# Four graph convolutions with the layer norm, the weight loads and the count differences moved

### Which function is being tuned?

```python
def transformer_conv(h, src, dst, Wq, bq, Wk, bk, Wv, bv, Ws, bs):
    q, k, v = h @ Wq + bq, h @ Wk + bk, h @ Wv + bv
    logits = sum(q[dst] * k[src], axis=-1) / sqrt(d)
    m = segment_max(logits, dst)
    e = exp(logits - m[dst])
    s = segment_sum(e, dst)
    agg = segment_sum((e / s[dst])[:, None] * v[src], dst)
    return agg + h @ Ws + bs

h = transformer_conv(x, ..., Wq0, bq0, ...)
h = relu(layernorm(h, ln0_g, ln0_b))
for i in range(3):
    hi = transformer_conv(h, ..., Wq[i], ...)
    h = relu(layernorm(hi + h, ln_g[i], ln_b[i]))
x = layernorm(x + h)
```

### What was edited?

- Weights of a convolution go to two sets of buffers kept across the phases. Those of conv 0 are loaded during the node phase, those of conv l+1 during conv l; each phase waits at its end for the loads that it made (12, before 14 at the head).
- At the head the transposes, the q, k and v/s products are cut to PSUM banks, with copies shared by ScalarE and VectorE. The first scores start when k is there; the rest of q and all of v/s are made between the scores of chunks 0 and 1. The k product is 64 columns wide instead of twice 64 copied ones.
- ScalarE copies a chunk's sums (`scalar_sums`) instead of VectorE. `fold` makes one small product for each chunk within the loop.
- The norm is done by chunk in the loop: `join` of chunk c-1 at the end of the body, `finish` of chunk c-2 in the middle of it, with `bn_stats`/`bn_aggr`; GpSimd computes (variance + eps) to the power -0.5. In conv 3 the closing norm follows in the same manner (`settle`).
- The loop of conv 1 to 3 runs its first two chunks and the last five unrolled.
- In conv 0 there are four row buffers instead of three, and the subtraction is done by GpSimd in two halves; the gather of chunk c+1 is issued ahead of the subtraction of chunk c.

```diff
-        for c in range(NC):
-            gather(c)
-
-    def vector_counts(self, dve, c):
-        dve.wait_ge(self.upto_in[c % self.buffers], 16 * (c // self.buffers + 1))
-        dve.wait_ge(self.before_in[c % 2], 16 * (c // 2 + 1))
-        logs = self.logs[c % self.buffers]
-        dve.tensor_tensor(logs[:, 0:N], logs[:, 0:N], self.before[c % 2][:, 0:N], ALU.subtract).then_inc(self.counted, 1)
+        def subtract(c):
+            pool.wait_ge(self.upto_in[c % self.buffers], 16 * (c // self.buffers + 1))
+            pool.wait_ge(self.before_in[c % 2], 16 * (c // 2 + 1))
+            for lo, hi in HALVES:
+                logs = self.logs[c % self.buffers][:, lo:hi]
+                pool.tensor_tensor(logs, logs, self.before[c % 2][:, lo:hi], ALU.subtract).then_inc(self.counted, 1)
+
+        gather(0)
+        for c in range(NC):
+            if c + 1 < NC:
+                gather(c + 1)
+            subtract(c)
+            after(c + 2)
...
+    def scalar_sums(self, act, c, i):
+        lo = P * (i % self.ring)
+        act.wait_ge(self.weighed, c + 1)
+        act.activation(self.sums[:, lo:lo + P], self.pa[:, 7, 0:P], ACT.Copy).then_inc(self.summed, 1)
...
-        sm = Softmax(nc, ph, dram, l, ring=3, buffers=3, unroll=3, ahead=2, counts=(l == 0))
+        sm = Softmax(nc, ph, dram, l, ring=3, buffers=3 if l else 4, unroll=3, ahead=2, counts=(l == 0), whole=False)
...
+            def root(n, i, k=0):
...
+                pool.tensor_scalar(known[:, :], of, LN_EPS, None, ALU.add).then_inc(guarded, 1)
+                pool.wait_ge(guarded, n * 2 + (k - 1) if l == 3 else n)
+                pool.tensor_tensor(to[:, :], known[:, :], power[:, :], ALU.pow).then_inc(last_rooted if k else rooted, 1)
...
+            first(0)
+            pe.wait_ge(k_even, 2)
+            first(1)
+            more_q(1)
+            more_q(2)
...
+            scores(1, 1, 3)
+            for g in (4, 5, 6):
+                vs_product(g)
+            pe.wait_ge(vs_out, NG)
+            pe.sem_inc(read_back, 1)
+
+            def fold(c, i):
+                pe.wait_ge(read_back, c + 1)
...
+                pe.matmul(pa[:, 3, 0:F], sm.sums[:, P * (i % 3):P * (i % 3) + P], sm.fold[:, :], start=True, stop=True).then_inc(sm.folded, 1)
...
                 look(0)
+                if i:
+                    pe.wait_ge(read_back, c)
                 look(1)
...
                 look(2)
                 look(3)
+                if i:
+                    fold(earlier(1), i - 1)
                 apply(4)
...
+            def join(c, i, s):
...
+                s.do(dve.tensor_scalar(den[:, :], sm.parts[:, ds(c * 2, 1)], sm.parts[:, ds(c * 2 + 1, 1)], 1e-30, ALU.add, ALU.max))
+                s.do(dve.reciprocal(den[:, :], den[:, :]))
+                dve.wait_ge(sm.folded, c + 1)
+                s.do(dve.scalar_tensor_tensor(a, pa[:, 3, 0:F], den[:, 0:1], chunk(res, c), ALU.mult, ALU.add))
+                dve.sem_inc(read_back, 1)
+                s.do(dve.bn_stats(stats[:, :], a))
+                dve.sem_inc(halved, 1)
+                dve.bn_aggr(m, stats[:, :]).then_inc(spread_known, 1)
+
+            def finish(c, i, s):
...
+                s.do(dve.scalar_tensor_tensor(a, a, m[:, 0:1], weights["gain"][:, :], ALU.subtract, ALU.mult))
+                dve.wait_ge(rooted, c + 1)
+                s.do(dve.scalar_tensor_tensor(a, a, rstd[i % 3][:, 0:1], weights["offset"][:, :], ALU.mult, ALU.add))
+                if l < 3:
+                    s.mark(dve.tensor_scalar(chunk(keep["h"], c), a, 0.0, None, ALU.max))
+                    return
...
                 sm.vector_odd(dve, c, 5)
+                if i > 1:
+                    finish(earlier(2), i - 2, stage_steps(earlier(2), 0))
                 peak(2)
                 peak(3)
                 if sm.has(c + 2):
                     sm.vector_neg(dve, c + 2, i + 2)
                 logs(1)
-                sm.vector_out(dve, c, i)
-                if l == 0 and sm.has(c + 4):
-                    sm.vector_counts(dve, c + 4)
-
-            sm.loop(dve, body)
-            s = Steps(dve, dv)
-            sm.vector_mean(dve, s, agg)
...
-            norm_vector(dve, s, w, 1, res[:, :, :], agg)
...
+                if i:
+                    join(earlier(1), i - 1, stage_steps(earlier(2), 1))
+                if l == 3 and i > 1:
+                    settle(earlier(2), stage_steps(earlier(2), 2))
```

More of the change, by code:

```diff
@@ L789, in node_phase @@
         pu = ph.ps("pu", [P, 512])
[L790 to L791 removed]
+        loaded, got, joined, turned, copied, mm, acted, dv, rows_in, weighted = (ph.sem(n) for n in (
+            "loaded", "got", "joined", "turned", "copied", "mm", "acted", "dv", "rows_in", "weighted"))
         block = ph.block()
@@ L807, in _ @@
             sp.dma_start(b5[:, :], column(io["L0_gnn_b5"])).then_inc(loaded, 16)
+            load_conv_weights(sp, io, keep["conv"][0], 0, weighted)
+            sp.wait_ge(weighted, 16 * CONV_LOADS)
         @block.gpsimd
@@ L903, in __init__ @@
         assert sorted(by_scalar + by_vector) == list(range(NG)) and by_scalar[-1] == NG - 1
-        assert unroll % ring == 0 and unroll % buffers == 0 and unroll <= 4
+        assert unroll % ring == 0 and (counts or unroll % buffers == 0) and unroll <= 4
         self.logs_d = dram["logs"].rearrange("(c p) s -> c p s", p=P)
@@ L976, in load, with pool_counts @@
                 again(c % n)
-    def pool_counts(self, pool, upto, before):
+    def pool_counts(self, pool, upto, before, after):
         def gather(c):
@@ L1126, in vector_mean, with conv_weights, sb, load_conv_weights @@
         s.mark(dve.tensor_tensor(out, self.flat[:, 0:NC * F].rearrange("p (c f) -> p c f", f=F), spread(self.den[:, :]), ALU.mult))
+def conv_weights(ctx, nc, k):
+    def sb(name, shape):
+        return ctx.enter_context(nc.sbuf_tensor(f"conv{k}_{name}", shape, F32))
+    return {"q": sb("wq", [AUG, 2 * F]), "k": sb("wk", [AUG, F]), "vs": sb("wvs", [AUG, 2 * F]),
+            "gain": sb("gain", [P, F]), "offset": sb("offset", [P, F])}
+CONV_LOADS = 12
+def load_conv_weights(sp, io, w, l, weighted):
+    if l == 0:
+        W = {k: io[f"L1_gnn_W{k}0"] for k in "qkvs"}
+        B = {k: io[f"L1_gnn_b{k}0"] for k in "qkvs"}
+        g_d, b_d = io["L1_gnn_ln0_g"], io["L1_gnn_ln0_b"]
+    else:
+        W = {k: io[f"L1_gnn_W{k}"][l - 1] for k in "qkvs"}
+        B = {k: io[f"L1_gnn_b{k}"][l - 1, :] for k in "qkvs"}
+        g_d, b_d = io["L1_gnn_ln_g"][l - 1, :], io["L1_gnn_ln_b"][l - 1, :]
+    for to, columns in ((w["k"], "k"), (w["q"], "qq"), (w["vs"], "vs")):
+        for n, of in enumerate(columns):
+            sp.dma_start(to[0:F, F * n:F * n + F], W[of]).then_inc(weighted, 16)
+            sp.dma_start(to[F:AUG, F * n:F * n + F], row(B[of])).then_inc(weighted, 16)
+    sp.dma_start(w["gain"][:, :], row(g_d).to_broadcast([P, F])).then_inc(weighted, 16)
+    sp.dma_start(w["offset"][:, :], row(b_d).to_broadcast([P, F])).then_inc(weighted, 16)
@@ L1141, in conv_phase @@
+        rstd = [ph.sb(f"rstd{u}", [P, 1]) for u in range(3)]
+        last_stats, last_moments, last_rstd = ph.sb("last_stats", [P, 6]), ph.sb("last_moments", [P, 2]), ph.sb("last_rstd", [P, 1])
         sm.dv = ph.sem("peak_steps")
@@ new lines, in conv_phase, with loop @@
+        block = ph.block()
+        h = keep["x"] if l == 0 else keep["h"]
+        BANKS = [(SW * b, min(SW, NP - SW * b)) for b in range(NG)]
+        Q_BANK = {0: 7, 1: 4, 2: 5, 3: 6, 4: 7, 5: 4, 6: 5}
+        VS_BANK = (6, 7, 4, 5, 6, 7, 4)
+        def loop(eng, body):
+            if l == 0:
+                for c in range(NC):
+                    body(c, c, lambda back, c=c: c - back)
+                return
+            for c in range(2):
+                body(c, c, lambda back, c=c: c - back)
+            turns = (NC - 5) // 3
+            with eng.Fori(0, turns) as it:
+                for i in range(2, 5):
+                    body(it * 3 + i, i, lambda back, i=i: it * 3 + (i - back))
+            for c in range(3 * turns + 2, NC):
+                body(c, c, lambda back, c=c: c - back)
@@ new lines, in _ @@
+            if l == 0:
+                sm.pool_counts(pool, keep["upto"], keep["upto_before"], lambda c: root(c - 7 + 1, c - 7) if c >= 7 else None)
+                for n in range(NC - 5, NC):
+                    root(n + 1, n)
+            else:
+                pool.reg_mov(turn, 1)
+                root(1, 0)
+                with pool.Fori(0, (NC - 1) // 3):
+                    for i in range(3):
+                        now = pool.snap(turn)
+                        pool.wait_ge(blank, 1)
+                        if l == 3:
+                            root(now, i, 1)
+                        pool.reg_add(turn, turn, 1)
+                        then = pool.snap(turn)
+                        pool.wait_ge(blank, 1)
+                        root(then, i + 1)
+                if l == 3:
+                    root(NC, NC - 1, 1)
@@ L1174, in _ @@
         @block.tensor
```

(159 more changed lines are left out.)

90 lines of the change are left out of this document (49 added, 41 removed).

### Where does the old version spend its time?

The page is one execution under the profiler, slowest core; times in us unless marked ns, Lnnn a source line. Parts: engine busy times, 40 slices in busy tenths (PEclk is TensorE's granted clock), DMA queues, the critical chain, the costliest instruction groups (busy, mean ns, idle before and its releaser), DMA issues. The chain is left out here.

```text
span 4341.2 us, 59280 instructions
## 1 busy us (share of the span) xinstructions
PE 2855.0 (66%) x19390; PEld 2081.3 (48%) x19390; DVE 2925.0 (67%) x4448; ACT 1237.4 (29%) x1942; POOL 1795.8 (41%) x1781
## 2 busy tenths in 40 slices
PE   1455565555533777699699699526676776673597
PEld 1233333333312544466466466315566665573365
DVE  8577777777334888466466466536777877784796
ACT  0111111111202677255255255101111111110384
POOL 6677777777621221000000000067777777762000
PEclk9877777777656889899799799656777777786698
DMA  5466667666404787244144144044656656551252
GB/s 194 95 168 170 175 170 176 169 172 173 92 10 182 304 324 303 77 161 148 60 164 148 46 176 149 1 75 87 116 110 122 115 112 120 114 108 38 90 205 82
DMA packets 736160, 596.76 MB, mean 137 GB/s; under 512 B 485079, under 2 KB 675348, under 8 KB 712524
## 3 DMA queue, kind: packets, MB, share of 16 engines
q1 hardware_dynamic: 462650, 389.91, 31.7%
q0 software_dynamic: 62080, 138.85, 11.3%
q10 hardware_dynamic: 211282, 66.03, 6.3%
HBM read 393.98 MB, written 200.61 MB: 137 GB/s over the span
## 5 line engine op out<-in xcount | busy, mean ns | idle before, releaser
L523 POOL DMA_INDIRECT ms_got_s<-table_src,ms_st_src x782 | 794.1, 1016 | 245.8 <-issue 236.2
L1613 POOL DMA_INDIRECT sh_got_s<-sheaf_src,sh_st_src x782 | 773.7, 989 | 243.3 <-issue 237.7
L1092 DVE CUSTOM_DVE_ANT_0 c_xs<-c_pa,c_logs 128x1024 f32<-128x1024 f32 (+1 forms) x400 | 379.1, 967 | 197.0 <-PE c_pa L1203 117.7
L126 POOL DMA_INDIRECT spread<-dst_tab,first_idx x25 | 24.3, 972 | 1133.2 <-DVEq L100 1125.9
L1036 PE MATMUL c_pa<-c_esT,c_v 128*64 128x128 f32 (+1 forms) x5000 | 400.8, 287 | 87.7 <-DVE c_esT L1106 61.2
L1795 PE MATMUL sh_pin<-ident,sh_term 128*128 128x128 f32 x3200 | 415.8, 297 | 21.9 <-DVEq L1711 21.9
L1795 PEld LDWEIGHTS sh_pin<-ident,sh_term 128*128 128x128 f32 x3200 | 413.5, 214 | 23.1 <-DVEq L1711 23.1
L1036 PEld LDWEIGHTS c_pa<-c_esT,c_v 128*64 128x64 f32 (+1 forms) x5000 | 278.6, 139 | 226.4 <-issue 119.8
L1203 PE MATMUL c_pa<-c_kT,c_q_st 64*128 64x512 f32 (+1 forms) x800 | 344.4, 552 | 43.3 <-DVE c_peaks L1092 27.8
L1018 PE MATMUL c_pa<-ident,c_xs 128*128 128x128 f32 x2500 | 370.6, 287 | 0.0
L653 PE MATMUL ms_pc<-ms_hot_l,ms_hot_x 128*125 128x256 bf16 (+1 forms) x1408 | 204.5, 305 | 199.3 <-DVE ms_hot_l L557 198.8
(11 more groups left out here) (373 smaller groups left out, 4948.0 us busy)
## 6 DMA issues: line engine op xcount, KB each, us to landing
c_logs<-logs SPq DMA_DIRECT2D x75, 1562.5 KB, 6.5
prefix<-ms_sums SPq DMA_DIRECT2D x44, 1792.0 KB
logs<-c_logs SPq DMA_DIRECT2D x25, 1562.5 KB, 7.4
at_logs<-logs SPq DMA_DIRECT2D x25, 1562.5 KB
runs<-ms_out_t ACTq DMA_DIRECT2D x200, 128.0 KB
sh_cont<-cont SPq DMA_DIRECT2D x100, 256.0 KB, 6.6
sums<-sh_out_t ACTq DMA_DIRECT2D x100, 256.0 KB
ms_seq<-in_dst_seq SPq DMA_DIRECT2D x200, 64.1 KB
```

The lines of the kernel that those rows point to most:

```text
L523: pool.indirect_dma_start(got_s[u][:, i, q, :], None, dram["table_src"], bass.IndirectOffsetOnAxis(st_src[u][:, i, q:q + 1].bitcast(U32), ...
L1092: dve.tensor_tensor_reduce(xs[:, lo:lo + m], scores(b, lo, m), logs[:, lo:lo + m], 1.0, -3e38, ALU.add, ALU.max, self.peaks[:, b:b + 1]).t ...
L1613: pool.indirect_dma_start(got_s[r][:, 4 * i + k, :], None, dram["sheaf_src"], bass.IndirectOffsetOnAxis(st_src[u][:, i, k:k + 1].bitcast(U ...
```

### How fast was the old version?

| what | value |
|---|---|
| time before, median of 3 | 4346.35 us |
| profiled execution: its own time, its span | 4343.04 us, 4341.2 us |
| busy: PE, DVE, ACT, POOL | 66%, 67%, 29%, 41% |
| first residual copy from PSUM (L1262), conv 0 and conv 3 | 1360.2 us, 2486.7 us |
| closing residual add (L1312), conv 0 and conv 3 | 1770.2 us, 2751.7 us |
| last stretch of conv 3, 2750 to 2785 us | 35 us, DVE busy 31.71, PE 1.49 |

### Faster or slower?

New time over old: 0.9735, so faster.

The kernel after took 4235.73 us (median of 4 runs, 4229.73 to 4237.72), the kernel before on the same chip 4348.89 us: a ratio of 0.9735, 95% interval 0.9716 to 0.9755. The change is worth about 113 us, where 204 were forecast. The profiled executions span 4341.2 and 4234.8 us, a difference of 106.4 us.

What follows compares the result with a forecast made beforehand. It took TensorE to bound conv 1 to 3, leaving only head and tail to shrink, and GpSimd's buffer waits, then DMA, to bound conv 0; 105 + 14 + 100 - 15 = 204 us gave 4142 us, range 4085 to 4210.

Steps and rivals of the forecast that it cites:

- the last term: Conv 1 to 3: the last stretch of conv 3 was to give about 14 us more.
- 20 and 22 less 6: Conv 1 to 3, each: head gives 20 us, tail falls from some 26 to about 4, folds return 6.
- the folds: Loops of conv 1 to 3: 25 folds return at about 0.25 us each, 6 us a convolution.
- delayed copies: Conv 1 to 3: steps added to VectorE fit its idle 4 us a chunk but delay odd copies, 15 us back.
- the 33 set aside: Loops of conv 1 to 3: costs of 6 us of folds a convolution and 15 us of delayed copies.
- 105 + 14 - 15: Conv 1 to 3: 35 us a convolution, 14 for conv 3's last stretch, less 15 for delayed odd copies.
- a subtraction on GpSimd leaves VectorE: Conv 0's loop: 25 subtractions of 3.42 us leave VectorE; one costs 7 us on GpSimd, about 10 with gathers.
- the term of 100 us for conv 0: Conv 0: at 13 us a chunk the loop saves about 80 us, head and tail 15 to 30.
- the floor of 298 us: Conv 0's loop: DMA is the next floor, 408 us times its share of 0.73.
- GpSimd waits for a buffer: Conv 0: chunk takes 16.3 us as GpSimd waits 146.5 us for peaks, 94.8 for stores; a fourth buffer helps.
- conv 0's head and tail: Ends of conv 0 were to save 15 to 30 us beside the loop's 80.
- The strongest way to slower: All four loops: small steps add 4 us a chunk on TensorE, conv 0 stays at 16 us: 4440 us; slower 0.04.

### Why the prediction missed

The kernel got faster by 113 us and not by the 204 forecast; 4235.73 us lies above the range of 4085 to 4210. The main cause of the gain is the shorter heads (a convolution up to its first transposition of exponentials) and tails (behind its last product with v) of conv 1 to 3, which together became 126.4 us shorter. The main cause of the missing part is that GpSimd's subtraction holds VectorE in conv 0, which became 10.8 us longer instead of about 100 shorter. With the subtraction alone back on VectorE the kernel took 4186.95 us.

- **Right, but for the last term's size: in conv 1 to 3 only head and tail can shrink, about 35 us each and 14 more behind conv 3.** (The terms, 20 and 22 less 6, make 36.) Measured: 38.5 us in conv 1, 41.0 in conv 2, 46.9 in conv 3, so the last gives 6 to 8 more and not 14. The head was forecast to give 20 us and gave 25.1 in conv 1. Putting q and v/s products back ahead of the scores left the time at 4231.29 us, so the order is not the reason. The trace puts most of it down to the absent load wait (6.38 us), the absent waits for whole-width copies (2.93, 2.93 and 3.87 us) and the shorter k product (7.21 to 3.01 us, at a granted clock of 0.78 and 1.00): 16.1 us of waits and 4.2 of the k product are 20.3 of the 25.1 us. No run takes these apart.
- **Right in one term, wrong in the other: the folds (one small product a chunk) return to the loop at 6 us, and delayed copies cost 15 us in all.** With folds and norm behind the loop again, conv 1's loop took 244.2 us against 253.1, which is 8.9 us or 0.36 us a chunk, where 0.25 were forecast. The kernel then took 4275.77 us, so moving the norm into the loop is worth 40 us net. The delayed copies did not show: TensorE stayed busy 253.0 of 253.1 us, and VectorE's added steps fitted in its idle time. The three loops together cost about 27 us against the 33 set aside, and conv 1 to 3 gave 126.4 us where 104 had been forecast (105 + 14 - 15).
- **Wrong: a subtraction on GpSimd leaves VectorE.** The prediction took it off VectorE's time and put nothing in its place, and this is the step that failed in the term of 100 us for conv 0. GpSimd's price was right: two halves take 6.96 us against 3.42 for the whole on VectorE, and I had said 7. But VectorE does not run freely beside it. VectorE's evening of 1,536 log counts, which reads its SBUF tile as both operands, took 6.86 us where it began during the subtraction and ended 1.63 us after GpSimd; on average it took 7.02 us against 1.75 before. That is 5.3 us a chunk, more than the 3.4 saved. In the even part of the loop the chunk went from 15.1 to 18.3 us, and not to 13. (The prediction's 16.3 us are a window of 408 us over 25 chunks, its ends included.) With the subtraction cut to two columns, a chunk took 11.9 us and the kernel 4100.13 us, so the work and its hold together cost 136 us. Conv 0's loop was then 286.5 us long, 79 us shorter than before the change, where about 80 were forecast. The DMA share was 1.01, and 11.9 us a chunk is just the floor of 298 us that the prediction had worked out for DMA. So without the hold the size forecast for conv 0's loop was in reach, though the reason given for it, the buffers, was not the limit.
- **Wrong: conv 0's chunk is long because GpSimd waits for a buffer.** With the subtraction on VectorE, three buffers gave 4184.45 us and four 4186.95, though with three GpSimd again waited 160 of 300 us for a buffer. So I read the 241 us that GpSimd waited in the kernel before as the slack of an engine that was early. What showed it was at hand: VectorE waited only 11.6 us for the gathered rows in that stretch, while it was busy 296 of 360 us and TensorE waited 61.2 us for its copies of transposed exponentials. By these rows VectorE and TensorE handing work to each other set the pace.
- **Sized apart: conv 0's head and tail** were to give 15 to 30 us and gave 39.6; the loop took back 50.4.
- **The strongest way to slower** had two halves. That GpSimd's subtraction would keep conv 0 at 16 us a chunk came near, at 18.3, though by another mechanism; that small steps would put 4 us a chunk on TensorE in all loops did not: 0.36 us in conv 1.

One part stays open. The mean granted clock in conv 0's loop was 0.90 before, 0.81 after and 0.99 with the subtraction cut to two columns, and TensorE's busy time there was 278, 309 and 260 us. No run holds the clock fixed, so how much of the 50.4 us is the hold itself and how much the lower clock that came with it is not shown. With the subtraction back on VectorE the evening took 1.75 us again and the clock over 16 chunks of that loop was 0.85, against 0.79 with it on GpSimd.

The Trainium skill bears on the hold. "SBUF — State Buffer", section "Who interferes with whom", says that a VectorE instruction with two inputs in SBUF contends with a GpSimd instruction that reads SBUF, and that an instruction with at most one SBUF input, outside its two-port modes, does not. Its section "SBUF: two separate sides" says that whichever of the two starts first gets the shared ports for its whole instruction and the other is blocked. The traces agree. The evening (twice the same SBUF tile) went from 1.75 to 7.02 us. A norm step on two SBUF tiles went from 0.28 to 3.19 us when two waits had shifted GpSimd's subtraction beside it. The peak operation with one input in PSUM took 1.22 us in both kernels. Where the evening began first, GpSimd's half took 5.09 us instead of 3.54. In one point the traces show more: an evening that began during GpSimd's first half was let in only after the second in 19 of 20 chunks. Read against the diff, those sections would have moved the chance of conv 0's gain before the kernel ran.

### What carries over to other kernels?

Before moving elementwise work from VectorE to GpSimd, list what VectorE runs at the same time: here its instructions that read two operands in SBUF stood still until GpSimd's instruction ended, and the profile counts that as busy time. Shifting the moment can just pick another victim: with two waits added on GpSimd the evening fell to 2.64 us, a norm step of 0.28 us rose to 3.19, and the kernel gained only 12 us. An engine's long wait for a free buffer is a limit only if the engine that needs its result waits for it: look at that wait first. To get the time of a chunk, go from one start to the next within the even part of the loop: a window that takes in its ends gave 16.3 us here, and the even part 15.1. Where TensorE is full in the loop but idle at the ends, moving norms, loads and copies off the ends pays even though a little of it returns (20 us off a tail for 9 us in the loop).

### What did the runs show of the hardware?

- A held VectorE instruction shows its start at once and a long duration. Its end, less GpSimd's end, was 1.63 us for an operation of 1.75 us, in two different kernels.
- While VectorE is held, GpSimd runs at full pace: in the kernel after, the median half of its subtraction took 3.50 us while VectorE lost 5.3 us a chunk. The hold also goes the other way. In three places an evening had begun before GpSimd's half, and the half took 5.09, 5.09 and 4.23 us instead of about 3.5 (one in the kernel after, two in the one with the shifted subtraction).
- GpSimd's 3.47 us against VectorE's 1.76 for the same 1,536 columns is 1.97 times. The Trainium skill, "GPSIMD Engine Reference", section "Elementwise — side-by-side cycle accounting", has 1.96 for another width; the traces agree.
- The k product of 14 matmul records with weights 64 columns wide, alternating between the two halves of the output partitions, took 3.01 us for 3,200 columns. In the kernel before it took 7.21 us with weights 128 wide, at a granted clock of 0.78. At a granted clock of 1.00, the q product of the run that had the q and v/s products back ahead of the scores took 4.78 us for 2,688 columns with weights 128 wide. I estimate from it 5.7 us for 3,200 columns, so about 2.7 us of the 4.2 are the narrower weights and the rest is the clock. The prediction had put no gain on it.
